# A two-stream language-model tower: one weave of stages for all engines, or one for each

### What does this kernel compute?

```python
h = dora_table[x]                      # embeddings + 2 * lora_a @ lora_b, columns normalized; the norm needs the whole table
h = h + rwkv(_layernorm(h))            # ln, k/v/r, bi_wkv (two scans along the sequence), Wo; ln, square(relu(.)) mlp, sigmoid gate
h = h + moe8(_layernorm(h))            # 8 experts 192->192, top 2
h = h + performer(_layernorm(h))       # softmax features, k_sum, ctx, attn, residual; ln, gelu mlp 768, residual
h = h + moe_shared(_layernorm(h))      # a shared and 3 routed experts, silu(x@gate) * (x@up) @ down, top 2
```

### What was edited?

Each engine gets a list of run lengths of its own (`WEAVES`), and with it an interleaving of its own of the same two sequences; SyncE takes GpSimd's. Within MID and within OTHER the order of stages stays the same on every engine, and no instruction of a stage is changed. The cut between NEW and MID moves by one stage, from ahead of wkv 11 to ahead of wkv 12, and the fetch of the next indices from behind 22 stages of OLD to behind 21.

```diff
@@ -246,40 +246,61 @@
         CHAIN += [("featT", 3), ("stab", 2), ("featT", 4), ("stab", 3), ("featT", 5), ("ctx", 0), ("ctx", 1)]
         CHAIN += [("attn", t) for t in range(TILES)] + [("norm", 4), ("lo", 4)] + [("mlp", j) for j in range(FT)] + [("mlp_out", t) for t in range(TILES)]
         CHAIN += [("norm", 5), ("lo", 5), ("route1", 0)] + EXPERTS1
-        TO_MID, TO_OLD = CHAIN.index(("wkv", 11)), CHAIN.index(("mlp", 4))
+        TO_MID, TO_OLD = CHAIN.index(('wkv', 12)), CHAIN.index(('mlp', 4))
         NEW, MID, OLD = CHAIN[:TO_MID], CHAIN[TO_MID:TO_OLD], CHAIN[TO_OLD:]
 
-        OTHER = OLD[:22] + [("fetch", 0)] + OLD[22:] + NEW
-
-        WEAVE = (
-            2, 2, 1, 3, 2, 2, 1, 4, 2, 3, 2, 3, 1, 1, 3, 2, 3, 1, 3, 2, 1, 1, 1, 1, 1, 3, 1, 1, 1, 2, 4, 2, 2, 2, 1, 2, 2,
-            3, 1, 4, 3, 3, 1, 1, 3, 1, 1, 4, 1, 1, 2, 2, 1, 1, 1, 2,
-        )
-        assert sum(WEAVE[0::2]) == len(OTHER) and sum(WEAVE[1::2]) == len(MID)
-        ORDER = []
-        for i, run_length in enumerate(WEAVE):
-            slots, first = (MID if i % 2 else OTHER), sum(WEAVE[i % 2:i:2])
-            ORDER += [(1 - i % 2, *slot) for slot in slots[first:first + run_length]]
-
-        def half_pass(mid, old, new):
-
-            for other, name, k in ORDER:
+        OTHER = OLD[:21] + [("fetch", 0)] + OLD[21:] + NEW
+
+        WEAVES = {
+            "tensor": (
+                0, 1, 1, 2, 1, 1, 2, 2, 2, 4, 2, 3, 2, 4, 3, 2, 1, 1, 2, 2, 1, 1, 1, 1, 1, 1, 1, 1, 3, 1, 1, 1, 1, 2, 6, 2, 1, 3, 2, 1,
+                1, 6, 4, 4, 1, 2, 3, 1, 2, 2, 2, 1, 2, 6,
+            ),
+            "vector": (
+                0, 1, 1, 2, 1, 1, 1, 5, 1, 1, 3, 1, 1, 2, 2, 4, 2, 2, 2, 1, 2, 2, 1, 3, 1, 1, 5, 1, 1, 1, 1, 2, 3, 1, 3, 1, 1, 1, 1, 2,
+                1, 2, 1, 4, 2, 1, 1, 2, 1, 1, 1, 1, 2, 1, 1, 2, 2, 3, 2, 1, 2, 5,
+            ),
+            "scalar": (
+                0, 1, 1, 1, 2, 4, 1, 3, 1, 1, 2, 3, 1, 2, 1, 1, 3, 2, 1, 2, 1, 1, 4, 2, 6, 3, 3, 2, 1, 1, 3, 3, 1, 1, 2, 3, 1, 9, 6, 1,
+                1, 2, 3, 1, 1, 2, 1, 1, 1, 2, 1, 4,
+            ),
+            "gpsimd": (
+                1, 1, 1, 2, 2, 1, 1, 2, 3, 1, 1, 3, 5, 1, 4, 6, 3, 3, 2, 1, 2, 1, 2, 5, 1, 3, 2, 1, 1, 3, 1, 2, 2, 1, 1, 2, 1, 2, 3, 3,
+                1, 1, 1, 3, 3, 1, 1, 3, 1, 1, 1, 1, 1, 2, 1, 2,
+            ),
+        }
+
+        def woven(engine):
+
+            order, runs = [], WEAVES[engine]
+            assert sum(runs[0::2]) == len(OTHER) and sum(runs[1::2]) == len(MID)
+            for i, run_length in enumerate(runs):
+                slots, first = (MID if i % 2 else OTHER), sum(runs[i % 2:i:2])
+                order += [(1 - i % 2, *slot) for slot in slots[first:first + run_length]]
+            return order
+
+        ORDERS = {engine: woven(engine) for engine in WEAVES}
+        ORDERS["sync"] = ORDERS["gpsimd"]
+
+        def half_pass(engine, mid, old, new):
+
+            for other, name, k in ORDERS[engine]:
                 chunk = (old if (name, k) in OLD else new) if other else mid
                 if chunk is not None:
                     yield name, k, *chunk
 
-        def opening(stage, first, last):
-
-            for slot in list(half_pass(None, None, (0, 0)))[first:last]:
+        def opening(engine, stage, first, last):
+
+            for slot in list(half_pass(engine, None, None, (0, 0)))[first:last]:
                 stage(*slot)
 
-        def all_passes(eng, stage, opened):
+        def all_passes(eng, engine, stage, opened):
             def run(mid, old, new):
-                for slot in half_pass(mid, old, new):
+                for slot in half_pass(engine, mid, old, new):
                     stage(*slot)
 
             end = (PASSES - 1) * UNIT
-            opening(stage, opened, None)
+            opening(engine, stage, opened, None)
             run((0, 0), None, (1, 0))
             run((1, 0), (0, 0), (0, UNIT))
             with eng.Fori(UNIT, end, UNIT) as u:
```

More of the change, by code:

```diff
@@ L349, in stage @@
                     sp.dma_start(out.rearrange("(n t p) c -> n p t c", p=P, t=TILES)[n], H[s]).then_inc(stored[s], UNIT)
-            opening(stage, 0, OPENED)
+            opening("sync", stage, 0, OPENED)
             with sp.Fori(0, LOADS // RING) as it:
@@ L364, in _ @@
                 sp.dma_start(wpiece[1][C1:P], a["wcat"][it, P:C, :]).then_inc(piece_in, 16)
-            all_passes(sp, stage, OPENED)
+            all_passes(sp, "sync", stage, OPENED)
             for s in range(STREAMS):
@@ L456, in stage @@
                     ln_once(3, s, it)
-            opening(stage, 0, OPENED)
-            all_passes(pool, stage, OPENED)
+            opening("gpsimd", stage, 0, OPENED)
+            all_passes(pool, "gpsimd", stage, OPENED)
         @block.scalar
@@ L601, in _ @@
                 nc.scalar.activation(wcat[:, 2, bass.ds(it * PIECE, PIECE)], wpiece[1], ACT.Copy, scale=WSCALE).then_inc(piece_hi, 1)
-            opening(stage, 0, OPENED)
+            opening("scalar", stage, 0, OPENED)
             act.wait_ge(table_mm, RING + LOADS + 1)
@@ L608, in _ @@
             act.wait_ge(norm_dve, NORM_STEPS)
-            all_passes(act, stage, OPENED)
+            all_passes(act, "scalar", stage, OPENED)
         @block.vector
@@ L1046, in stage @@
                     last.then_inc(*q.step(s))
-            opening(stage, 0, OPENED)
-            all_passes(dve, stage, OPENED)
+            opening("vector", stage, 0, OPENED)
+            all_passes(dve, "vector", stage, OPENED)
         @block.tensor
@@ L1284, in _ @@
             pe.wait_ge(const_dve, 4)
-            opening(stage, 0, OPENED)
+            opening("tensor", stage, 0, OPENED)
             pe.wait_ge(norm_dve, 2)
@@ L1295, in _ @@
             pe.wait_ge(norm_dve, NORM_STEPS)
-            all_passes(pe, stage, OPENED)
+            all_passes(pe, "tensor", stage, OPENED)
 def kernel(**inputs):
```

### What did one profiled run look like?

One profiled execution on the slowest core, in us unless ns is written; L12 is line 12 of the kernel. 1 busy time (PEld: TensorE's weight loads), 2 busy tenths in 40 slices (PEclk: granted clock), 3 DMA queues, 4 the chain that ended last, 5 costly groups with the idle time before them and its releaser, 6 DMA issues.

```text
span 1626.9 us, 19824 instructions
## 1 busy us (share of the span) xinstructions
PE 1210.2 (74%) x7414; PEld 835.5 (51%) x7414; DVE 1055.8 (65%) x2134; ACT 558.1 (34%) x767; POOL 227.0 (14%) x308
## 2 busy tenths in 40 slices
PE   3655316577987599759975996599777987699678
PEld 2333214265656465546653764566465656465546
DVE  4677673767576846784677567866777576847423
ACT  3565312144324341524152414342234224342131
POOL 9000012110201120012101021102110201100000
PEclk8777557778997799769985998699878997799679
DMA  8996000000000000000000000000000000000000
GB/s 303 373 371 243 1 0 11 1 0 1 12 10 1 1 12 1 10 1 9 4 10 2 1 11 10 0 1 11 11 1 0 11 11 0 1 1 10 2 0 10
DMA packets 20571, 59.75 MB, mean 37 GB/s; under 512 B 4859, under 2 KB 13988, under 8 KB 16900
## 3 DMA queue, kind: packets, MB, share of 16 engines
q1 hardware_dynamic: 15892, 52.14, 8.9%
q0 software_dynamic: 4592, 6.46, 1.5%
HBM read 55.44 MB, written 3.15 MB: 36 GB/s over the span
## 4 chain that ended last, share of the span: by engine, by line
PE 51%; DVE 27%; issue 9%; DMA 7%; ACT 4%; SPq 1%; POOL 1%; DVEq 0%; ACTq 0%; PEldq 0%; POOLq 0%
PE ps L1063 19%; PE ps L1069 7%; DMA xh<-in_wcat 7%; PE ps L1258 5%; PE ps L1222 5%; PE ps L1148 3%; PE ps L1206 3%; PE ps L1109 2%; DVE ws L813 2%; DVE big_b L836 2%; DVE stab L936 2%; DVE norm L717 2%; DVE tok L918 1%; DVE xh L765 1%; ACT xh L484 1%
## 5 line engine op out<-in xcount | busy, mean ns | idle before, releaser
L1063 PE MATMUL ps<-xh,wcat 128*128 128x512 f16 x1560 | 382.3, 399 | 47.6 <-DVE xh L765 45.3
L1063 PEld LDWEIGHTS ps<-xh,wcat 128*128 128x128 f16 x1560 | 154.2, 102 | 239.5 <-DVE xh L765 51.9
L1109 PE MATMUL ps<-ident,norm 128*64 128x128 f32 (+1 forms) x384 | 69.6, 341 | 178.8 <-DVE norm L717 100.1
L395 POOL TENSOR_TENSOR rstd<-rstd,half 128x4 f32<-128x4 f32 x64 | 69.5, 1085 | 800.7 <-DVE rstd L713 797.8
L585 ACT ACTIVATE big_a<-ps 128x512 f32<-128x512 f32 x96 | 57.3, 597 | 334.5 <-PE ps L1063 334.3
L1069 PE MATMUL ps<-wcat,xh 128*128 128x384 f16 (+3 forms) x1120 | 144.9, 274 | 17.2 <-DVE xh L765 13.3
L1109 PEld LDWEIGHTS ps<-ident,norm 128*64 128x64 f32 (+1 forms) x384 | 51.9, 156 | 194.4 <-DVE norm L717 107.1
L1258 PE MATMUL ps<-down,big_b 128*128 128x192 f32 x768 | 135.0, 328 | 6.6 <-DVE big_b L1028 6.6
L1028 DVE TENSOR_TENSOR big_b<-ps,big_a 128x512 f32<-128x512 f32 x96 | 66.4, 692 | 105.9 <-PE ps L1063 98.6
L1258 PEld LDWEIGHTS ps<-down,big_b 128*128 128x128 f32 x768 | 125.2, 190 | 14.9 <-DVE big_b L1028 10.5
L483 ACT ACTIVATE ps<-ps,ln_cols 128x512 f32<-128x512 f32 (+1 forms) x48 | 35.6, 741 | 277.4 <-PE ps L1109 277.4
(11 more groups left out here) (236 smaller groups left out, 2043.3 us busy)
## 6 DMA issues: line engine op xcount, KB each, us to landing
big_a<-in_embeddings SPq DMA_DIRECT2D x14, 1344.0 KB, 12.3
big_b<-in_embeddings SPq DMA_DIRECT2D x14, 1344.0 KB, 12.2
norm<-in_wcat SPq DMA_DIRECT2D x7, 494.5 KB, 8.4
xh<-in_wcat SPq DMA_DIRECT2D x14, 247.2 KB, 13.4
out<-tok SPq DMA_DIRECT2D x8, 384.0 KB
big_a<-in_lora_a SPq DMA_DIRECT2D x14, 112.0 KB, 15.9
big_b<-in_lora_a SPq DMA_DIRECT2D x14, 112.0 KB, 15.9
down<-in_down POOLq DMA_DIRECT2D x1, 1152.0 KB, 19.0
```

The lines of the kernel that those rows point to most:

```text
L395: nc.gpsimd.tensor_tensor(rstd[s][:, i_out, :], in0, half[:], ALU.pow).then_inc(*q)
L1063: last = nc.tensor.matmul(dst, w, xh[s][0:rows, plane, t0:t1], start=(n == 0), stop=(n == len(terms) - 1))
L1109: last = nc.tensor.transpose(bank[0:chans.stop - chans.start, src[part], t * P:(t + 1) * P], NX[s][:, t, chans], ident[:])
```

### How long did it take before?

| | before |
|---|---|
| median of 3 runs | 1618.74 us |
| the profiled execution | 1628.66 us, span 1626.9 us |
| PE busy (matmul) | 1210.2 us, 74% |
| PE weight loads | 835.5 us, 51% |
| DVE busy | 1055.8 us, 65% |
| ACT busy | 558.1 us, 34% |
| POOL busy | 227.0 us, 14% |
| mean granted TensorE clock | 0.833 of full |
| half pass, steady (first L1129 to last, 7 periods) | 169.0 us |

### What was expected?

No engine was taken as full: TensorE sits in gaps that other engines set. Gains of 1 + 2.5 and about 0.5 us made 4 us a half pass, 28 us over seven: 1619 - 28 = about 1591 us, range 1560 to 1622.

### Faster or slower?

The kernel now needs 3.7% less time.

The changed kernel took 1563.28 us, the median of 4 runs (1561.4 to 1566.5), against 1620.69 us for the kernel before (4 runs beside it): a ratio of 0.9634, 95% interval 0.9602 to 0.9667, some 57 us less. The profiled executions differ by a little more, 1563.46 against 1628.66 us, as that of before was 8 us above its median.

What follows compares the result with a forecast made beforehand.

Steps and rivals of the forecast that it cites:

- the last term of the sum: Work done in idle time elsewhere, outside the middle chunk's fourth and new chunk's first LayerNorm: about 0.5 us a half pass.
- The attn stretch: Around attn and norm 4, middle chunk: transposes about 1 us later, first mlp matmul about 1 us earlier; 1 us gained.
- The first LayerNorm of the new chunk: At norm 0, a 7.21 us gap: embed 1 and norm 0 moved earlier among the feat steps; 2.5 us a half pass.
- The way to the other side: DVE's scans delay norm 4 by 3 us, feat 3's delay cancels the rest: about 1640 us; chance of slower 0.19.

### Why was the prediction right in direction and half as large as it should have been?

The forecast was 28 us faster, 4 us in each of seven half passes; it was 57 us, from 1620.7 to 1563.3 us. The profiled half passes, taken from one `out 0` on TensorE to the next, went from 170.6 to 162.2 us, 8.4 us less. The range, 1560 to 1622 us, held it, 3 us from its end.

**The main cause, with its number.** TensorE's waits fell from 33.2 to 25.6 us a half pass, because each engine's list puts its own independent work where it would otherwise wait for another. The piece that the rest hangs on is DVE's wkv chain. DVE now takes wkv 6 and 7 before attn's results, and wkv 8 to 11 before lo 4, so that it does 19.75 instead of 14.74 us of work in the 20.3 us from TensorE's first attn matmul to norm 4's transposes. With the stretch from wkv 5 to lo 4 alone in its old order the kernel took 1625.1 us, ratio 1.0001 (0.9981 to 1.002): the whole gain is gone. Its half pass was 8.2 us longer than the changed kernel's: 3.4 us more wait at out 0 (the matmuls that take the wkv chain's result), 2.5 more ahead of the first mlp matmul, 2.3 more busy time. But the stretch is no cause by itself: with it alone in its new order, and all else as before, the kernel took 1612.8 us, ratio 0.9924.

**The step that failed: the last term of the sum.** I gave 0.5 us a half pass to work done in idle time elsewhere, and said only that DVE would be 3 us further ahead into the next pass, without following what that lead buys. It measured 2.3 us of waits, all at the start of the pass: those at mlp_out 0 (the mlp's last matmuls, 0.84 us), out 0 (0.42 us) and mix_r 0 (1.08 us) are gone. Two things make it. TensorE's own list moves out 0 ahead of mlp_out 0, and norm 1 ahead of mlp_out 2: with the order of the pass start alone put back the kernel took 1583.9 us, ratio 0.9731, and the waits at mlp_out 0 and mix_r 0 were back, that at out 0 was not. And DVE is early enough for that list. With DVE's chain late and that list kept, in the 1625.1 us kernel, TensorE waited 3.03 us at out 0 while the operands of mlp_out 0 lay ready, and most matmuls of out 0 then ran at half clock (granted 0.51). With mlp_out 0 swapped back ahead of out 0 in that kernel it took 1614.0 us, 0.8 of the 3.7 points, since 2.1 us of the wait moved on to norm 1.

**The attn stretch: right in kind, too small by 1.5 us.** I had the transposes of norm 4 about 1 us later, as the scans that DVE now takes first exceed the idle time they fill, and the first mlp matmul about 1 us earlier. In one half pass of each trace, attn's statistics end 2.2 us later, where I had 3, and wkv 8 and 9 behind them take 2.3 us less than wkv 6 did. So the transposes start 20.3 us after the first attn matmul in both; over six half passes it is 20.1 us on average before and 20.3 after, and the wait ahead of them 10.5 and 10.4 us. Then wkv 10 and 11 take 2.5 us less than wkv 7 and 8 did, and the wait ahead of the first mlp matmul went from 5.39 to 2.86 us. What I left out is that wkv 5, 2.7 us, now stands ahead of the copy of ctx 1, on which TensorE's attn waits. It cost nothing there, 1.2 us of wait in both kernels, because the new order of the stretch ahead brings DVE to it early; with the attn stretch alone new the wait was 2.4 us.

**The first LayerNorm of the new chunk: right in size, not in its parts.** I had 2.5 us a half pass net, the whole of the head start, and named a return at stab and featT without a number. The 7.4 us wait ahead of norm 0 went entirely; the wait at the feature matmuls rose from 2.1 to 5.1 us and that at kv 0 from 0.3 to 2.2 us. From norm 3 to featT the waits fell from 11.6 to 8.8 us, 2.8 us. What the stretch does for others was missed: with it alone put back the kernel took 1594.9 us, 1.7 points of the ratio or some 28 us, 3.9 us a half pass. The waits inside it are 2.4 us of these, 1.2 us are at ctx, where TensorE then waits for DVE's wkv 5, and 0.7 us is longer busy time, with 0.4 us less elsewhere.

**Sum as measured.** 2.5 us at the first mlp matmul, 2.8 around norm 0 and 2.3 at the pass start are the 7.6 us of waits; 0.5 us is TensorE's shorter busy time, and 0.3 of the 8.4 us stay unassigned.

**The way to the other side** was that DVE's scans would delay norm 4 by 3 us and feat 3's delay cancel the rest. Norm 4 came 0.3 us later on average, and the stages behind feat 3 did wait more, inside the net of 2.8 us. What no rival had is that a half of the change can be worth nothing without the other.

**Must the lists differ?** With DVE's list given to all engines the kernel took 1792.8 us, 10% more than before: TensorE waited 48.4 us a half pass, and ahead of the transposes of six LayerNorms instead of two. This shows only that the other engines can't take DVE's list as it is. The one part that was tried in a form that a common list could hold, DVE's attn stretch, gave 0.8%. A common list tuned anew from the new order wasn't tried, so what the best one would do stays open, and with it how much of the gain needs lists that differ.

By the Trainium skill, "PSUM — Partial Sum Buffer", section "Engine vs sequencer instructions", the queues of ScalarE, VectorE and GpSimd are strictly first in, first out, and TensorE's matmuls start and complete in program order. The trace of the 1625.1 us kernel agrees: TensorE stood 3.03 us at out 0 with mlp_out 0 ready behind it for 2.2 of them.

### What carries over to other kernels?

Where two streams share in-order engines, the stages' dependences don't ask for one order on all of them. In this kernel the engine that makes a result (DVE) did well with the dependent steps back to back, and the one that waits for it (TensorE) with the other stream's work between them. Judge a move not by its own wait but by what the engine's lead or lag does to the next stages, and test parts in combination: here two of three stretches were worth nothing without the third, and the third 0.8% without them. A wait filled with the work that had filled the next one mostly moves: 3.2 us a half pass gone at out 0 brought 2.1 us at norm 1 and 0.8 us at mlp_out 0.

### What did the runs show of the hardware?

The same scan on DVE took 1.75 us or 3.13 us. It is the long one when GpSimd's multiply of wkv 6 is under way as the scan starts. A scan that is under way when the multiply starts keeps its 1.77 us. So it was in the kernel before:

```profile
1043.76 1.77 DVE L812 TENSOR_TENSOR_SCAN ws<-ws 128x774 f32<-128x774 f32 x1
1044.58 2.38 POOL L443 TENSOR_TENSOR big_a<-big_a,ws 128x768 f32<-128x768 f32 x1
1045.44 3.13 DVE L813 TENSOR_TENSOR_SCAN ws<-ws 128x774 f32<-128x774 f32 x1
```

In the kernel after the multiply starts earlier against DVE's chain, and for six of the eight chunks the long scan moved with it, from the second scan of wkv 6 to its first:

```profile
989.34 2.23 POOL L464 TENSOR_TENSOR big_a<-big_a,ws 128x768 f32<-128x768 f32 x1 [25.45 <-ACT big_a L555]
990.11 3.08 DVE L833 TENSOR_TENSOR_SCAN ws<-ws 128x774 f32<-128x774 f32 x1
993.11 1.74 DVE L834 TENSOR_TENSOR_SCAN ws<-ws 128x774 f32<-128x774 f32 x1
...
995.74 1.77 DVE L833 TENSOR_TENSOR_SCAN ws<-ws 128x774 f32<-128x774 f32 x1
```

The multiply ends at 991.57 us; from there to 993.19 us are 1.6 us, nearly a whole scan. In the kernel before I had taken 3.13 us for the length of wkv 6's last scan; 1.4 us of it was this.

By the Trainium skill, "SBUF — State Buffer", section "SBUF: two separate sides", a GpSimd operation that reads SBUF and a DVE operation with two SBUF inputs contend for a shared pair of ports, an exclusive lock held for the whole instruction. The trace agrees: the scan took 1.3 us longer than alone, and the multiply still ran for 1.46 us when it started.
